# Linear attention: where VectorE scales one head's queries, and when ScalarE copies them

**Profiler page.** How to read it: one execution, slowest core, us unless ns; L and a number is a source line. 1 busy time by engine, 2 the same in 40 slices (tenths; PEclk the granted TensorE clock), 3 DMA queues, 4 the chain that set the end, 5 groups by cost and what they waited for, 6 DMA issues and landing times.

```text
span 1052.6 us, 19069 instructions
## 1 busy us (share of the span) xinstructions
PE 1006.4 (96%) x6781; PEld 791.4 (75%) x6781; DVE 770.3 (73%) x1568; ACT 679.1 (65%) x1245; POOL 539.5 (51%) x455
## 2 busy tenths in 40 slices
PE   7999999999999998699999999999999999999997
PEld 4333333457788987599988989898898788888996
DVE  5899999646766856799989999899866374334843
ACT  4588888765553447788888888887745353333454
POOL 3351310114068551889898898898324001346543
PEclk9999999999999999899999999999999999999999
DMA  4443443223224301552244233431401124555100
GB/s 98 90 79 58 77 66 60 63 65 119 79 86 133 43 1 31 177 169 107 96 150 156 98 106 129 148 116 67 156 7 44 39 61 123 146 157 153 61 21 21
DMA packets 83626, 96.21 MB, mean 91 GB/s; under 512 B 29912, under 2 KB 68524, under 8 KB 81484
## 3 DMA queue, kind: packets, MB, share of 16 engines
q1 hardware_dynamic: 82800, 94.05, 31.8%
q10 hardware_dynamic: 732, 0.95, 0.3%
HBM read 82.29 MB, written 1.41 MB: 80 GB/s over the span
## 4 chain that ended last, share of the span: by engine, by line
PE 55%; DVE 10%; POOL 4%; ACT 4%; issue 3%; DVEq 2%; DMA 1%; POOLq 0%; ACTq 0%
PE late_bank L65 8%; PE late_bank L66 7%; PE late_bank L67 7%; PE lin_pair L65 3%; PE lin_pair L67 3%; PE lin_pair L66 3%; PE gold_bank L65 3%; PE lin_pair L1866 3%; PE gold_bank L67 3%; PE gold_bank L66 3%; DVE lin_conv_k L2325 2%; PE lin_pair L1952 2%; DVE lin_conv_q L2325 2%; PE lin_pair L1960 2%; PE s_sum L65 1%
## 5 line engine op out<-in xcount | busy, mean ns | idle before, releaser
L744 ACT ACTIVATE attn_probs<-attn_rows_k 128x512 f32<-128x512 f32 x256 | 138.9, 595 | 24.1 <-PE attn_rows_k L590 20.9
L590 PE MATMUL attn_rows_k<-attn_q_stack,attn_k_stack 50*128 50x512 f32 x256 | 93.8, 445 | 0.0
L3154 DVE TENSOR_TENSOR late_mids<-late_mids,late_bank 128x512 f32<-128x512 f32 (+1 forms) x50 | 34.3, 687 | 77.6 <-PE late_bank L67 74.6
L855 DVE TENSOR_REDUCE attn_row_max<-s_sum 128x1 f32<-128x1024 f32 x62 | 75.6, 1220 | 10.2 <-PE attn_rows_q L574 5.0
L603 PE MATMUL attn_ctx<-attn_probs,attn_v 128*32 128x256 f32 x1024 | 81.5, 391 | 1.6
L855 DVE TENSOR_REDUCE attn_row_max<-attn_rows_q 128x1 f32<-128x1024 f32 x62 | 75.9, 1224 | 8.7 <-PE attn_rows_q L574 5.2
L65 PE MATMUL late_bank<-net_x_part_low,late_w_T 128*128 128x512 f32 (+1 forms) x192 | 77.9, 406 | 0.0
L66 PE MATMUL late_bank<-net_x_part_low,late_w_T 128*128 128x512 f32 (+1 forms) x192 | 76.1, 396 | 0.0
L67 PE MATMUL late_bank<-net_x_part_low,late_w_T 128*128 128x512 f32 (+1 forms) x192 | 76.0, 396 | 0.0
L1611 POOL TENSOR_TENSOR gold_mids<-gold_mids,s_later 128x512 f32<-128x512 f32 x32 | 51.9, 1656 | 46.3 <-DMA s_later<-gold_weights 46.3
L3254 POOL TENSOR_TENSOR late_mids<-late_mids,late_raw_w_T_last 128x512 f32<-128x512 f32 x22 | 29.4, 1355 | 90.2 <-DMA late_raw_w_T_last<-top_weights 90.2
(11 more groups left out here) (493 smaller groups left out, 3563.3 us busy)
## 6 DMA issues: line engine op xcount, KB each, us to landing
s_raw_w_o<-query_norms SPq DMA_DIRECT2D x16, 1024.0 KB, 4.8
lin_mix<-decay_sums SPq DMA_DIRECT2D x16, 512.0 KB, 5.9
lin_q_dec<-decay_sums SPq DMA_DIRECT2D x16, 512.0 KB, 7.0
s_later<-gold_weights SPq DMA_DIRECT2D x16, 256.0 KB, 3.5
attn_k_stack<-s_part SPq DMA_DIRECT2D x30, 128.0 KB, 3.6
s_raw_ring<-in_L_ffn_Wg SPq DMA_DIRECT2D x12, 256.0 KB, 2.8
s_raw_ring<-in_L_ffn_Wu SPq DMA_DIRECT2D x12, 256.0 KB, 3.1
attn_k_stack<-s_part SPq DMA_DIRECT2D x33, 64.0 KB, 2.3
```

The costliest lines, as they stand in the source:

```text
L590: pe.matmul(out, k_stack[rows, h % SLOTS, t * P:(t + 1) * P], q_stack[rows, h % SLOTS, :], start=True, stop=True).then_inc(scored_k, 1)
L744: act.activation(probs[:, (2 * k + odd) % PB, side * HALF:(side + 1) * HALF], ring_bank(("exped", 4 * k + n + 1)), ACT.Exp).then_inc(exped, 1)
L855: dve.tensor_reduce(row_max[h % 2][:, tile:tile + 1], ps_tile[tile_bank(n)][:, :], axis=AX, op=ALU.max)\
L3154: dve.tensor_tensor(out, out, bank[2 * (v % 2) + 1][0:TILE_ROWS[i], :], ALU.mult).then_inc(up_taken, 1)
```

**Timings so far.**

| what | before |
|---|---|
| median of 2 runs | 1055.9 us (1054.62 to 1057.17) |
| the profiled execution's own time | 1054.74 us |
| its span | 1052.6 us |
| busy over the span: PE, DVE, ACT, POOL | 96%, 73%, 65%, 51% |
| PE busy from 440 to 760 us | 314.58 of 320 us |
| DVE, ACT, POOL busy from 440 to 760 us | 289.86, 267.28, 275.49 us |
| granted clock of PE from 440 to 760 us | 1.00 of full in each stretch of 20 us |
| matmuls of a 128x512 projection, mean | 395 to 417 ns each, one starts every 235 ns |

**Computes.**

```python
q = silu(causal_dwconv(hidden_states @ Wq, qconv_w, qconv_b))   # 4 taps along the tokens
k = silu(causal_dwconv(hidden_states @ Wk, kconv_w, kconv_b))
v = hidden_states @ Wv
beta = sigmoid(hidden_states @ Wb + bb)
gate = silu(hidden_states @ Wg)
q = layernorm(q.reshape(Bs, Ls, H, DK), qn_w, qn_b)             # per head
k = layernorm(k.reshape(Bs, Ls, H, DK), kn_w, kn_b)
def step(S, inp):
    q_t, k_t, v_t, b_t = inp
    b = b_t[..., None, None]
    S = (1.0 - b) * S + b * (v_t[..., :, None] * k_t[..., None, :])
    return (S, jnp.einsum('bhvk,bhk->bhv', S, q_t))
_, os = lax.scan(step, S0, (qs, ks_, vs, bs))
o = os.transpose(1, 0, 2, 3).reshape(Bs, Ls, H * DV) * gate
return o @ Wo
```

**Modification.** In step n, VectorE scales the queries of head n-1 after the key convolution of n and the gate of n-2, no longer between the two convolutions. ScalarE makes `q_T` of head n-1 after the SiLU of head n's keys and the copy of its values, no longer before them. The last step, the first two heads and all operations themselves are as they were.

```diff
@@ act (ScalarE)
             if live(n):
                 silu_q(n)
+                silu_k(n)
+                copy_v(n)
             if live(n - 1):
                 q_transposed(n - 1)
-            if live(n):
-                silu_k(n)
-                copy_v(n)
@@ dve (VectorE)
             if live(n):
                 convolve(n, 0, 3, self.q_tapped, self.q_conved)
-                scale_q(n - 1)
                 convolve(n, 1, 1, self.k_tapped, self.k_conved)
             else:
                 last_rows_k()
                 last_centre_q()
                 scale_q(n - 1)
             gate(n - 2)
             if live(n):
+                scale_q(n - 1)
                 variances(n, 0, 3, self.q_rowed, self.stats_turned, self.q_var)
                 variances(n, 1, 2, self.k_rowed, self.k_rstd, self.k_var)
```

**After the run.** Slower: a run takes 0.91% more time than it did.

| what | before | after |
|---|---|---|
| median | 1057.17 us (11 runs) | 1067.24 us (12 runs) |
| ratio to before, 95% interval | | 1.0091 [1.0061, 1.0122] |
| the profiled execution: its own time, its span | 1054.74, 1052.6 us | 1062.90, 1061.1 us |
| mean granted clock of the profiled execution | 0.991 | 0.991 |
| PE busy from 440 to 740 us | 296.43 us | 290.60 us |

The account below looks back on a forecast made before the run. The prediction took TensorE to bound the linear attention, busy 314.58 of 320 us. From 1055.9 us it subtracted 2.5 for the freed key convolution and added 1 for stalls: 1054.4 us, between 1051.0 and 1058.0 us.

Parts of the forecast that it names:

- TensorE sets the time, and others' gains are worth only its idle time: Linear attention: TensorE is busy 314.58 of 320 us, so other engines' gains are worth at most its few idle microseconds.
- A late broadcast no longer reaches the key convolution, about 2.5 us saved: Key convolution: no longer held by scaling that waits for centred queries through DRAM; about 2.5 of TensorE's 3.3 us wait saved.
- The scaling adds 1.2 us ahead of the query variances, 0.3 us of slack is left, 1 us in all: Between gate product and query variances: gate-to-power grows from 5.5 to 6.7 us against TensorE's 7.1; few stalls, 1 us lost.
- k_T ends near 5.2 us after the outputs, the scores start near 6.2, which holds: ScalarE's copies: q_T (1.24 us) now precedes k_T (1.20 us), yet k_T ends near 5.2 us, before scores near 6.2.
- The rival: Scores: GpSimd's product on values or slow variance delays power 0.5 us in 14 steps; about 1060 us, no separate chance.

**Why the prediction was wrong.**

The forecast was 1054.4 us (1051.0 to 1058.0); the kernel took 1067.24 us, a ratio of 1.0091 [1.0061, 1.0122]. The main cause: moved behind the gate, VectorE's scaling of the queries runs into GpSimd's work on key rows and values, so that it takes 1.7 us on average (1.56 in most steps, up to 2.56) where it takes 1.22 alone, and it now stands in the chain from the outputs over gate, scaling, variances and power to the turned statistics, which sets the length of every step. With GpSimd kept still during the scaling (half of a bias addition left out and one product held back) every scaling took 1.22 us and the kernel 1056.36 us, ratio 0.9995 [0.9958, 1.0031]; either edit without the other left the scalings held, and ratios of 1.0065 and 1.0057.

- **"TensorE sets the time, and others' gains are worth only its idle time": right as the upper bound.** It said what could be gained, not what could be lost: that TensorE was busy for 314.58 of 320 us says nothing of how long the chain beside it was.
- **"A late broadcast no longer reaches the key convolution, about 2.5 us saved": right in size.** TensorE's waits for that convolution fell from 3.3 to 0.9 us. But a late broadcast still reaches the scaling: when GpSimd waited 2.39 and 2.65 us for the means and deviations, its additions on the key rows came later, and the scalings behind them took 2.30 and 2.56 us.
- **"The scaling adds 1.2 us ahead of the query variances, 0.3 us of slack is left, 1 us in all": the step that failed, on both sides.** The forecast let the chain take 6.7 us from the start of the gate to the end of the power, and TensorE 7.1 us from the outputs to the point where it needs the power.
  - TensorE's side was too long. With GpSimd kept still, its scores start 5.26 us after the outputs have ended and the four tiles of scores ahead of the statistics take 0.89 (673.93 to 674.82 before), so it needs the power after about 6.15 us; the power came after 6.67. The 7.1 counted 1.1 us from the outputs to the turning of the keys, which was 0.70 with GpSimd still, and took the rest from a step in which TensorE had waited 1.67 us for the key convolution and its next turning began 1.13 us after the keys', not 0.88. So 0.5 us was missing even with a scaling of 1.22 us: TensorE waited 5.6 us in 14 steps. Every step then took about 21.3 us, which is also the average of the uneven steps before (20.79 to 22.88), and the kernel came out as fast as before.
  - The chain's side was too short. Ahead of the variances the scaling meets the second pass over the key rows in nearly every step. From the start of the gate to the end of the power it was 6.98 us (586.73 to 593.71), and 6.64 with a scaling of 1.22. With no slack, whatever the scaling is held for comes on top of the step: steps with scalings of 1.22, 1.56 and 2.33 us took 21.30, 21.64 and 22.42 us. In the changed kernel the holds of 13 scalings add to 6.5 us of the 6.8 us by which 14 steps grew.
  - When TensorE turned the statistics 0.9 us later in its own list, with the scalings held as they were, the kernel took 1060.7 us, ratio 1.0027 [0.9997, 1.0056]: both the collision and the missing slack are needed for the loss.
- **"k_T ends near 5.2 us after the outputs, the scores start near 6.2, which holds": missed in 13 of 14 steps.** TensorE was ready for the scores 5.26 us after the outputs, not 6.2, and k_T ended after 5.41 us or more (5.41 to 6.41). With GpSimd kept still during the scaling k_T ended after 5.08 us or less in all 14 steps and the scores were not late; one wait of 0.9 us for k_T stood ahead of head 0's scores. So this too follows from held scalings more than from ScalarE's order: with that order alone TensorE waited for k_T once, 0.2 us, and the ratio was 0.9972.
- **The rival, 0.5 us in each of 14 steps and about 1060 us, came close in its size, and was right that the power would be late in every step, but named another reason.** GpSimd was idle for 0.86 us when the variances came, so it was not its product that made the power late, but what it did to VectorE before.

The clue stood in the profile before, in GpSimd's rows beside the one scaling of 1.73 us (663.26 to 664.99):

```profile
663.17 0.74 POOL L2414 TENSOR_TENSOR lin_part_gate<-lin_w_gate,lin_part_gate 128x256 fp32r<-128x256 f32 x1
663.86 3.38 POOL L2459 TENSOR_TENSOR lin_k_rows<-lin_normed_k,early_norm_row 128x1024 f32<-128x1024 f32 x1
```

The scaling began 0.09 us after GpSimd's operation on the gate weights and ended 1.08 us after it (663.91), just as the held scalings of the changed kernel do; the pass over the key rows, which began while the scaling ran, took 3.38 us instead of 2.4. I read the 1.73 as a run time and did not ask why that one was longer.

The Trainium skill, in SBUF — State Buffer, "Summary: rules for kernel authors", says that when a VectorE operation has two inputs in SBUF (the engines' main on-chip memory) while the GpSimd operation reads SBUF, the one that issues second fully blocks until the first has finished. The trace agrees: of two operations that met, the second ended about its own duration after the first (1.08 us for a scaling of 1.22, 1.78 us for a product of 1.92). By that rule the new place of the scaling, from 1.14 us after the start of the gate, should have been compared with GpSimd's list.

What stays open: why the steps before differed in length (in the first half for the most part 20.8 to 20.9 and 21.3 to 21.7 us in turn); and whether turning the statistics later gives back all or only most, as its interval reaches from no loss to 0.56%.

**What to carry to other kernels.**

An operation's duration can depend on its place: before moving it on one engine, look at what the other engines run at the new place, and at outliers of the same operation in the profile, which show what a meeting costs. Where the bounding engine is 98% busy, also add up the second longest chain from wait to wait, and take both sides of the slack from a typical step and not from one that had waited; what an operation takes beyond the slack is paid in every step. A busy sum that grows without new work can be the sign of a collision. A short wait behind a matmul can be missing from the list of waits: compare the starts.

**What the runs showed of the hardware.**

- An element-wise VectorE operation with both inputs in SBUF and a GpSimd operation that reads SBUF did not run side by side. VectorE's scaling, 1.22 us alone, started at 587.87 us and ended at 589.43, 1.08 us after GpSimd's addition had ended (588.35); GpSimd's product, 1.92 us alone, started at 588.30, while the scaling ran, and ended at 591.21, 1.78 us after it. The time for which an operation is held is recorded as its own duration, not as idle time.
- The gate's product, with one input in PSUM (the matmuls' output memory), ran beside the same addition (586.73 to 587.95 against 585.96 to 588.35) and kept its 1.22 us; the addition kept its 2.39 us.
- With half of the bias addition left out on GpSimd the kernel was not faster than with the product merely held back (1.0065 [1.0037, 1.0093] and 1.0057 [1.0034, 1.0079]): the earlier product began ahead of every second scaling and held it for 1.1 us.
